# Joining projection and heads of two attentions, and spreading a four-bit stage's x work over its tiles

### What is the reference?

```python
x = L0_attn_emb                                     # (8, 512, 256)
x = x + 0.5 * _L0_ffn_ref(_layernorm(x), ...)       # routed: 2 experts + shared, hidden 1024
x = x + _L0_attn_ref(_layernorm(x), ...)            # 8 heads of 32, interleaved rope
x = x + 0.5 * _L0_ffn_ref(_layernorm(x), ...)
x = x + 0.5 * _L1_ffn_ref(_layernorm(x), ...)       # four-bit, hidden 704
x = x + _L1_attn_ref(_layernorm(x), ...)            # 16 query heads, 4 key/value heads of 64
x = x + 0.5 * _L1_ffn_ref(_layernorm(x), ...)

def fp4_linear(x, w):      # both operands rounded in blocks of 16 to the grid 0, .5, 1, 1.5, 2, 3, 4, 6
    return einsum('bsk,nk->bsn', fp4_quant_dequant(x), fp4_quant_dequant(w))
# _L1_ffn_ref: fp4_linear(silu(fp4_linear(x, w_gate)) * fp4_linear(x, w_up), w_down)
```

### What was edited?

The projection and the heads of each attention become one stage: each engine runs its second program right behind its first, with no barrier between. The SyncE program issues the loads of the first heads (six in the interleaved attention, four in the grouped one) ahead of the stores of the last four groups. New waits stand where buffers of the two halves share memory. In the interleaved attention two arrays change places in the arena, in the grouped one `prob` is laid out ahead of the sums.

```diff
 # qkv0_sync
             for n in range(NG2):
                 b, kind = divmod(n, 2)
+                if n == NG2 - 4:
+                    sp.wait_ge(S["ab_ps"], NG2)
+                    sp.wait_ge(S["v_ps"], NBATCH)
+                    attn0_loads(sp, S, 0, EARLY0)      # EARLY0 = 6
                 sp.wait_ge(S["lo"], n + 1)
 # attn0_loads(first, end), before: attn0_sync over all heads
-                if n == (NBATCH - 2) * H0:
-                    for i in range(4):
-                        sp.wait_ge(common[f"qk0_st{i}"], 64 * NG2 // 4)
-                    for i in range(2):
-                        sp.wait_ge(common[f"v0_st{i}"], 64 * NBATCH // 2)
+                if h == 0:
+                    for m in (2 * b, 2 * b + 1):
+                        sp.wait_ge(common[f"qk0_st{m % 4}"], 64 * (m // 4 + 1))
+                    sp.wait_ge(common[f"v0_st{b % 2}"], 64 * (b // 2 + 1))
 # attn0_gpsimd
+            pool.wait_ge(S["v_ps"], NBATCH)
 # attn0_scalar
+                if e == 2 * TT * D // SEQ:
+                    act.wait_ge(S["lo"], NG2)
 # attn0_tensor
-            pe.wait_ge(S["ones"], 2)
+            pe.wait_ge(S["xT_lo"], KD * NBATCH)
             for g in range(NG0 + TAIL0):
+                if g == LS0:
+                    pe.wait_ge(S["ones"], 2)
+                    pe.wait_ge(S["by_sin"], NG2 - 1)
+                if g == LA0:
+                    pe.wait_ge(S["by_sin"], NG2)
+                    pe.wait_ge(S["v_lo"], 2 * NBATCH)
 # qkv1_sync
+                if n == NG - 4:
+                    sp.wait_ge(S["ab_ps"], NG)
+                    sp.wait_ge(S["v_ps"], NBATCH)
+                    attn1_loads(sp, S, 0, EARLY1)      # EARLY1 = 4
...
-            for i in range(4):
-                sp.wait_ge(S[f"st{i}"], 16 * NG // 4)
-            for i in range(2):
-                sp.wait_ge(S[f"vst{i}"], 16 * NBATCH // 2)
 # attn1_scalar
+                    if e == QT1:
+                        act.wait_ge(S["lo"], NG)
...
+                if t == 0:
+                    for slot in range(4):
+                        act.wait_ge(S[f"st{slot}"], 16 * NG // 4)
 # attn1_tensor
+                if g == 0:
+                    pe.wait_ge(S["by_sin"], NG - 2)
+                if t == 0:
+                    pe.wait_ge(S["summed"], sums_before(NG - 2))
+                if a == 0:
+                    pe.wait_ge(S["by_sin"], NG)
+                    pe.wait_ge(S["v_lo"], 2 * NBATCH)
 # stages
+        def behind(first, second):
+            def both(engine, S):
+                first(engine, S)
+                second(engine, S)
+            return both
+
+        def joined(one, two):
+            return (one[0] + " " + two[0],) + tuple(behind(a, b) for a, b in zip(one[1:], two[1:]))
...
-        for name, stage in (("ffn_a", routed), ("qkv_b", qkv0), ("attn_b", attn0), ("ffn_c", routed_again), ("ffn_d", fp4),
-                            ("qkv_e", qkv1), ("attn_e", attn1), ("ffn_f", fp4_final)):
+        for name, stage in (("ffn_a", routed), ("attn_b", stage_b), ("ffn_c", routed_again), ("ffn_d", fp4),
+                            ("attn_e", stage_e), ("ffn_f", fp4_final)):
```

In both four-bit stages the work on x of the next batches moves between tiles. The rounding of x goes in two halves, the statistics too. ScalarE's part of it moves one tile earlier, and GpSimd dequantises two tiles of x in each of tiles 1 and 2 instead of four in tile 1. VectorE's step for one tile:

```diff
                 if begun:
                     h_more(g - 1, 1 - q)
-                if t == 3 and left >= 2:
+                if t == 0 and left:
+                    x_unit(b + 1)
+                if t in (1, 2) and left:
+                    x_more(b + 1, t - 1)
+                if t == 2 and left >= 2:
                     shift(b + 2)
                 dve.wait_ge(S["mult"], g + 1)
                 amax(F_.h_amax, F_.h[:, q, :], S["h_amax"])
-                if t == 0 and left:
-                    x_amax(b + 1)
-                if t == 1 and left:
-                    x_more(b + 1)
+                if t in (1, 2) and left:
+                    x_less(b + 1, t - 1)
+                if t == 3 and left >= 2:
+                    x_amax(b + 2)
                 dve.wait_ge(S["h_amax"], g + 1)
                 nscale(F_.h_nscale[:, q, :], F_.h_amax, S["h_nscale"])
-                if t == 0 and left:
-                    x_nscale(b + 1)
+                if t == 3 and left >= 2:
+                    x_nscale(b + 2)
...
-                if t == 0 and left:
-                    x_inv(b + 1)
+                if t == 3 and left >= 2:
+                    x_inv(b + 2)
                 dve.wait_ge(S["h_inv"], g + 1)
                 unit(F_.h[:, q, :], F_.h_inv, S["h_unit"])
-                if t == 0 and left:
-                    x_unit(b + 1)
                 if begun:
                     h_less(g - 1, 1 - q)
-                if t == 1 and left:
-                    x_less(b + 1)
-                if t == 2 and left >= 2:
-                    ln_moments(dve, S, b + 2)
+                if t == 0 and left >= 2:
+                    stats(b + 2, 1)
+                if t == 1 and left >= 2:
+                    variance(b + 2)
+                if t == 3 and left >= 3:
+                    stats(b + 3, 0)
                 if not (first and t < LAG4):
                     add_y(g - LAG4)
```

More of the change, by code:

```diff
@@ L1164, in macaron @@
             prob = F.take(NP, SEQ)
+            F.at = Qkv0.F.at - 3 * 2 * SEQ
+            o_all = F.take(2, QT0, D)
+            F.at = Qkv0.F.at
             o_sb = F.take(2, SEQ)
-            o_all = F.take(2, QT0, D)
             neg_max = F.take(3, QT0)
@@ L1188, in macaron, with attn0_loads @@
                     S_ITEM[QT0 * head + kind] = len(S_ITEM) + len(M_ITEM)
+        EARLY0 = Attn0.NQ
         def attn0_sync(sp, S):
+            attn0_loads(sp, S, EARLY0, NH0)
+        def attn0_loads(sp, S, first, end):
             A = Attn0
-            for n in range(NH0):
+            for n in range(first, end):
                 b, h = divmod(n, H0)
                 at = n % A.NQ
-                if n == (NBATCH - 2) * H0:
-                    for i in range(4):
-                        sp.wait_ge(common[f"qk0_st{i}"], 64 * NG2 // 4)
-                    for i in range(2):
-                        sp.wait_ge(common[f"v0_st{i}"], 64 * NBATCH // 2)
+                if h == 0:
+                    for m in (2 * b, 2 * b + 1):
+                        sp.wait_ge(common[f"qk0_st{m % 4}"], 64 * (m // 4 + 1))
+                    sp.wait_ge(common[f"v0_st{b % 2}"], 64 * (b // 2 + 1))
                 both = [qk0_d[b, kind, :, :, :, h * HT0:(h + 1) * HT0].rearrange("c a i s -> (a i) c s")
@@ L1554, in fp4_scalar @@
             for t in range(TT):
-                step(0, t, True, 2)
-            with act.Fori(1, NBATCH - 2) as b:
+                step(0, t, True, 3)
+            with act.Fori(1, NBATCH - 3) as b:
                 for t in range(TT):
-                    step(b, t, False, 2)
-            for left in (1, 0):
+                    step(b, t, False, 3)
+            for left in (2, 1, 0):
                 for t in range(TT):
@@ L1578, in xv @@
                 else:
-                    pool.wait_ge(S["xq"], b)
+                    pool.wait_ge(S["xq"], 2 * (b - 1) + t // 2 + 1)
                     pool.wait_ge(S["xT_ps"], TT * (b - 1) + t + 1)
@@ L1594, in step @@
                     hv(g - 1, 1 - t % 2, first and t < 3)
-                if t == 2 and left >= 2:
+                if t in (1, 2) and left:
+                    for slot in range(2 * t - 2, 2 * t):
+                        xv(b + 1, slot)
+                if t == 1 and left >= 2:
                     ln_gpsimd(pool, S, b + 2)
-                if t == 1 and left:
-                    for slot in range(TT):
-                        xv(b + 1, slot)
             ln_gpsimd(pool, S, 0)
@@ L1605, in fp4_gpsimd @@
             for t in range(TT):
-                step(0, t, True, 2)
-            with pool.Fori(1, NBATCH - 2) as b:
+                step(0, t, True, 3)
+            with pool.Fori(1, NBATCH - 3) as b:
                 for t in range(TT):
-                    step(b, t, False, 2)
-            for left in (1, 0):
+                    step(b, t, False, 3)
+            for left in (2, 1, 0):
                 for t in range(TT):
@@ L1653, in x_unit, with x_half, x_more, x_less @@
                 unit(xn, F_.x_inv, S["x_unit"])
-            def x_more(b):
+            def x_half(half):
+                return slice(half * TT * D // 2, (half + 1) * TT * D // 2)
+            def x_more(b, half):
                 dve.wait_ge(S["x_abs"], b)
[L1657 to L1661, removed]
+                round_(xn[:, x_half(half)], x_size[:, x_half(half)], ALU.add, S["x_more"])
+            def x_less(b, half):
+                dve.wait_ge(S["x_more"], 2 * (b - 1) + half + 1)
+                round_(xn[:, x_half(half)], x_size[:, x_half(half)], ALU.subtract, S["xq"])
+            def stats(b, half):
+                for t in range(2 * half, 2 * half + 2):
+                    last = nc.vector.bn_stats(ln_stats[:, t, :], x[:, b * TT + t, :])
+                if half:
+                    last.then_inc(S["ln_stat"], 1)
+            def variance(b):
```

(50 more changed lines are left out.)

### What does the profiler show before the change?

The page is one execution under the profiler, slowest core; times in us unless marked ns, Lnnn a source line. Parts: engine busy times, 40 slices in busy tenths (PEclk is TensorE's granted clock), DMA queues, the critical chain, the costliest instruction groups (busy, mean ns, idle before and its releaser), DMA issues. The chain is left out here.

```text
span 3102.6 us, 48969 instructions
## 1 busy us (share of the span) xinstructions
PE 2782.5 (90%) x16752; PEld 2339.7 (75%) x16752; DVE 2182.2 (70%) x4076; ACT 1795.9 (58%) x3497; POOL 1575.9 (51%) x1444
## 2 busy tenths in 40 slices
PE   7999987399997999997999786999999999996998
PEld 6899876256664888886889565777777777776888
DVE  6533446288885754446887696888888888886886
ACT  3444444177774444543555443788888888884554
POOL 3201147489996421123322497676666766662332
PEclk9999999699998999998999898999999999998999
DMA  5357524644442135742000487322222222201000
GB/s 185 136 206 274 198 77 147 198 111 96 96 94 70 61 150 175 266 153 83 1 0 1 137 294 292 101 69 72 67 67 72 72 72 65 70 25 56 14 20 21
DMA packets 277281, 338.47 MB, mean 109 GB/s; under 512 B 157830, under 2 KB 204166, under 8 KB 270150
## 3 DMA queue, kind: packets, MB, share of 16 engines
q1 hardware_dynamic: 261451, 234.66, 24.8%
q0 software_dynamic: 11520, 95.24, 8.3%
q10 hardware_dynamic: 4091, 5.77, 0.5%
HBM read 219.83 MB, written 115.74 MB: 108 GB/s over the span
## 5 line engine op out<-in xcount | busy, mean ns | idle before, releaser
L152 PE MATMUL psum<-rounded 128*128 128x512 f32 (+3 forms) x1728 | 628.4, 364 | 96.6 <-DVE x L1700 32.7
L2239 POOL TENSOR_TENSOR plain<-plain 128x512 f32<-128x512 f32 x512 | 516.7, 1041 | 248.4 <-DVE plain L2292 248.4
L153 PE MATMUL psum<-rounded 128*128 128x512 f32 (+3 forms) x1728 | 609.5, 353 | 0.0
L154 PE MATMUL psum<-rounded 128*128 128x512 f32 (+3 forms) x1728 | 607.9, 352 | 0.0
L2255 ACT ACTIVATE plain<-psum,plain 128x512 f32<-128x512 f32 x512 | 353.8, 691 | 165.1 <-DVE plain L2282 164.8
L2282 DVE TENSOR_REDUCE plain<-psum 128x1 f32<-128x512 f32 x512 | 351.6, 687 | 137.9 <-PE psum L2333 125.4
L152 PEld LDWEIGHTS psum<-rounded 128*128 128x128 f32 (+1 forms) x1728 | 339.3, 196 | 137.7 <-issue 69.0
L645 DVE TENSOR_TENSOR rounded<-plain,rounded 128x512 fp32r<-128x512 f32 x272 | 194.2, 715 | 350.6 <-ACT rounded L452 345.2
L162 POOL TENSOR_TENSOR plain<-plain 128x256 f32<-128x256 f32 (+2 forms) x131 | 158.6, 1226 | 423.7 <-DVE plain L1632 377.2
L154 PEld LDWEIGHTS psum<-rounded 128*128 128x128 f32 (+1 forms) x1728 | 338.5, 196 | 34.6
L153 PEld LDWEIGHTS psum<-rounded 128*128 128x128 f32 (+1 forms) x1728 | 339.7, 197 | 22.7
(11 more groups left out here) (216 smaller groups left out, 5975.4 us busy)
## 6 DMA issues: line engine op xcount, KB each, us to landing
rounded<-qk_d SPq DMA_DIRECT2D x640, 64.0 KB, 2.0
qk_d<-rounded SPq DMA_DIRECT2D x40, 1024.0 KB, 4.7
rounded<-qk_d SPq DMA_DIRECT2D x256, 128.0 KB, 2.7
qk_d<-rounded SPq DMA_DIRECT2D x64, 256.0 KB
y_sorted<-plain SPq DMA_DIRECT2D x19, 512.0 KB, 4.4
plain<-x_sorted SPq DMA_DIRECT2D x18, 512.0 KB, 12.1
v_d<-rounded SPq DMA_DIRECT2D x32, 256.0 KB, 5.3
rounded<-v_d SPq DMA_DIRECT2D x64, 128.0 KB, 2.5
```

Source lines behind the costliest of these rows:

```text
L152: nc.tensor.matmul(out_, w_hi, v_hi, start=start, stop=False)
L153: nc.tensor.matmul(out_, w_hi, v_lo, start=False, stop=False)
L154: return nc.tensor.matmul(out_, w_lo, v_hi, start=False, stop=stop)
L2239: nc.gpsimd.tensor_tensor(pr, pr, A.r_sum[:, at:at + 1].to_broadcast([P, SEQ]), ALU.mult).then_inc(S["norm"], 1)
```

### How fast was the old version?

| | |
|---|---|
| median of 3 runs | 3102.02 us (3095.48 to 3104.09) |
| profiled execution | 3104.77 us, span 3102.6 us |
| TensorE busy | 2782.5 us (90%), granted clock 0.956 of full |
| VectorE / ScalarE / GpSimd busy | 2182.2 / 1795.9 / 1575.9 us |
| 560 to 600 us | TensorE busy 7.48 us of 40, clock 0.62, DMA 197 GB/s |
| 600 to 620 us | TensorE busy 4.66 us of 20, clock 0.50, DMA 187 GB/s |
| 1912 to 1938 us | TensorE busy 1.42 us of 26, clock 0.62, DMA 293 GB/s |
| 1540 to 1570 us (four-bit stage) | TensorE busy 27.29, VectorE 24.68, GpSimd 9.70 us of 30 |

### Faster or slower?

Run time went up by 2.4%.

The changed kernel takes 3174.04 us (median of 4 runs, 3172.33 to 3180.1) against 3102.01 us before: 2.4% slower, ratio 1.0241 with a 95% interval of 1.0223 to 1.0259. The profiled execution has a span of 3178.4 us; TensorE's mean granted clock over it is 0.944, before it was 0.956.

What follows compares the result with a forecast made beforehand. The prediction took TensorE to set the pace in both four-bit stages and around both attentions. Gains of 9 (interleaved), 14 (grouped) and 13 us (four-bit stages) sum to 36 us, so 3066 us, range 3044 to 3088.

Steps and rivals of the forecast that it cites:

- Joined grouped attention: TensorE's 24.58 us wait in the grouped attention: the first copy of turned probabilities starts near 1938, 14 us earlier.
- Joined interleaved attention: Interleaved attention: scores begin near 584, not 614.45, but head 6 waits behind overtaken stores; only 9 of 30 us count.
- The sum of both: Gains forecast at the two joined attentions together: 9 us interleaved and 14 us grouped.
- VectorE's loop in the four-bit stages: Loop of VectorE and GpSimd behind TensorE's waits for x; spreading x work saves 1 us a batch, 13 us in all.
- tiles of 8.9, 8.4, 7.4 and 7.8 us become about 7.9 each: Four-bit stages: a batch's four tiles even out as each carries 1.1 to 1.7 us of x work; 1 us a batch.
- The other side that was named: Four-bit stages: smaller VectorE operations ahead of the rounding lengthen all four tiles by 1 us, giving 3125 us; slower 0.04.

### Why was the prediction wrong?

The main cause of the outcome is one move that the prediction passed over. ScalarE's normalisation of the batch after next went from the end of tile 3 to the end of tile 2, while the last two dequantisations of the previous x, which free its buffer, went from tile 1 to tile 2. ScalarE then stood 9.62 us at the normalisation with the next tile's copies behind it. With the normalisation alone put back to tile 3 the kernel took 3076.29 us, and not 3174.04 us: that line is 98 us, more than the whole loss of 72 us. With the dequantisations done in tile 1 instead, and the normalisation left at the end of tile 2, the kernel took 3106.72 us.

```diff
-                if t == 3 and left >= 2:
+                if t == 2 and left >= 2:
                     normalise(b + 2)        # waits until GpSimd is done with all four x tiles
```

Point by point:

- **Joined grouped attention, forecast 14 us.** Right: TensorE's wait fell from 24.58 to 8.79 us, and with the joints alone the stretch from VectorE's first statistics of x to its last addition to x took 1065.6 us in place of 1082.9, 17.3 us less. Counted from those statistics, the copy that needs every store landed came at 210.1 us, where the forecast's 1938 us is 212.9: the four stores behind the loads went out in 3.51 us, and not in four times 3.
- **Joined interleaved attention, forecast 9 us of a 30 us earlier start.** The mechanism was right: scores began at 578.79 us, and TensorE then stood 24.12 us for head 6 behind the stores that had been overtaken. The size was 4.3 us with the joints alone (538.6 in place of 542.9 us), 9 was too much. Counted from the first statistics, that kernel scored head 6 at 184.7 us in place of 189.4, 4.7 us earlier: its load went out at 179.0 us, where the forecast had 176, and the score followed 5.7 us later, where it had 4. The single traces differ by a few us: this stretch took 535.6 to 539.2 us in the four kernels with joints, 542.9 and 545.4 us in the two without.
- **The sum of both.** 23 us were forecast, 13.3 us measured with the joints alone (3089.35 us). The two stretches gave 21.6 us; a wait of TensorE in the second routed stage grew from 4.3 to 11.1 us, behind a load of weights that took some 7 us longer from its issue to its use. That term was missing. Why the load takes longer stays open.
- **VectorE's loop in the four-bit stages, forecast 1 us a batch, 13 us in all.** Near for what it looked at. The steps from product to product of the first, second and fourth tile became 7.7, 7.8 and 7.6 to 8.1 us, where the forecast said 7.9 (the fourth had been 8.0 us in most batches, not 7.8). With the normalisation back in tile 3 the four steps were 7.7, 7.8, 8.0 and 8.5 us. A four-bit stage then took 241.8 us from first to last product, with the old order 247.4: 11.2 us in two stages. By the medians the spreading gained 13.1 us (3089.35 to 3076.29), in runs that lie up to 18 us apart, so that the match with 13 is partly luck.
- **The step that failed: "tiles of 8.9, 8.4, 7.4 and 7.8 us become about 7.9 each".** The loop held VectorE and GpSimd only. The third step became 17.1 us in place of 7.4, because ScalarE's normalisation, which stands in that tile and waits for GpSimd, was not in the sum. Both four-bit stages took 291 us between first and last product, where they had taken 246 and 247; twice 44.5 us is 89 us, and 89 less the 13 of the joints is 76 us, near the measured loss of 72. The changed functions of the four-bit stage alone, with the attentions in separate stages, cost 87.3 us (3189.96 us).
- **The other side that was named** (VectorE pieces ahead of the rounding lengthen every tile by 1 us) did not happen; only the third step grew.

Only part of what a four-bit stage lost is idle time. In one four-bit stage TensorE was busy for 238.96 us at a mean granted clock of 0.91; with the normalisation put back it did the same work in 224.77 us at 0.99. The two stages differ by 49.5 us: 14.2 us of longer busy time at the lower clock, and 35.3 us of waits. Windows over one such stage, of the changed kernel and then of the kernel with the normalisation put back (columns: stretch and length, busy time and instructions of TensorE, its weight loads, VectorE, ScalarE and GpSimd, granted clock, DMA share, GB/s):

```profile
1458.30:1749.60 291.30, 238.96 (x1572) 230.63 (x1571) 204.78 (x358) 128.04 (x269) 67.78 (x64) 0.91 0.00 1
```

```profile
1450.50:1692.30 241.80, 224.77 (x1573) 217.35 (x1572) 205.95 (x359) 128.35 (x269) 67.81 (x64) 0.99 0.00 1
```

That ScalarE lets nothing pass a waiting instruction is what the trace shows: its copy of turned x, whose transposes on TensorE had ended by 1597.15 us, started at 1604.80 us, right behind the normalisation. The Trainium skill says so too, on its page Perfetto Trace Analysis, section Tensor Engine Instruction: "ACT/DVE/GPSIMD are strict FIFO". By that sentence it can be read off the diff that the copies stand behind the normalisation's two waits; how long they stand is what the trace gives.

### What carries over to other kernels?

When work is spread over the steps of a pipeline, write down for every engine that takes part, the lightly used ones too, which wait each moved instruction now meets and what stands behind it in that engine's program. ScalarE was busy for 128 of the stage's 291 us and still set its pace. A load moved ahead of stores in one queue gains its own lead only until the first load that was left behind the stores: here scores began 30 us earlier, and 4.3 us were left of it. Price that load.

### What was not expected of the hardware?

A stall of 6.91 us in a batch cost more than its length. TensorE ran at a granted clock of 1.00 (2.4 GHz) up to it; over the 7 us of the stall the mean is 0.72, and over the 8 us after it, fully busy, 0.82, so part of them at 1.2 GHz. The matmul of 128x512 behind the stall took 0.79 us, the same one after a wait of only 0.20 us took 0.50 us. Windows of the changed kernel, then two rows of its timeline:

```profile
1590.00:1599.00 9.00, 8.21 (x58) 7.65 (x56) 8.57 (x19) 2.46 (x5) 4.20 (x4) 1.00 0.00 0
1599.00:1606.00 7.00, 0.09 (x2) 0.04 (x1) 1.40 (x3) 3.18 (x8) 2.54 (x3) 0.72 0.00 0
1606.00:1614.00 8.00, 8.00 (x49) 7.85 (x50) 3.93 (x7) 3.60 (x8) 0.00 (x0) 0.82 0.00 0
1614.00:1630.00 16.00, 15.77 (x112) 15.09 (x111) 14.59 (x26) 8.25 (x17) 2.79 (x2) 1.00 0.00 0
```

```profile
1605.96 0.79 PE L1854 MATMUL psum<-rounded 128*128 128x512 f32 x1 [6.91 <-ACT rounded L1523]
...
1622.69 0.50 PE L1854 MATMUL psum<-rounded 128*128 128x512 f32 x1 [0.20 <-ACT rounded L1523]
```
